# Cross-attention: value projections of the next heads in groups of four, four and five instead of five pairs and a three

### What does this kernel compute?

```python
def _L0_xattn_ref(x, context, w_q, w_kv, w_out, b_out):
    scale = DIM_HEAD ** (-0.5)
    q = (x @ w_q).reshape(b, n, HEADS, DIM_HEAD)
    kv = (context @ w_kv).reshape(b, m, 2, HEADS, DIM_HEAD)
    k, v = (kv[:, :, 0], kv[:, :, 1])
    attn = jnp.einsum('bnhd,bmhd->bhnm', q, k) * scale
    attn = jax.nn.softmax(attn, axis=-1)
    out = jnp.einsum('bhnm,bmhd->bnhd', attn, v).reshape(b, n, INNER)
    return out @ w_out + b_out
```

### Which lines change?

The pairs of value projections at steps 3, 5, 7, 9 and 11 become groups of four at steps 5 and 9, and the tail of the block has five in place of three. No other step moves against its neighbours; the number of every operation stays as it was.

```diff
-    values = {t: ([], [("V", t - 3), ("V", t - 2)]) for t in range(3, MT, 2)}
-    tail = [("SH", 0)] + [("V", t) for t in range(MT - 3, MT)] + first_keys(1)
+    values = {t: ([], [("V", u) for u in range(t - 5, t - 1)]) for t in (5, 9)}
+    tail = [("SH", 0)] + [("V", t) for t in range(8, MT)] + first_keys(1)
     return steps + block(1, join(nxt, values, chain(0, 0)), maxima_of(0), tail)
```

### What did one profiled run look like?

How to read it: one execution, slowest core, us unless ns; L and a number is a source line. 1 busy time by engine, 2 the same in 40 slices (tenths; PEclk the granted TensorE clock), 3 DMA queues, 4 the chain that set the end, 5 groups by cost and what they waited for, 6 DMA issues and landing times. The chain is left out here.

```text
span 1991.4 us, 32747 instructions
## 1 busy us (share of the span) xinstructions
PE 1743.3 (88%) x10682; PEld 1219.5 (61%) x10682; DVE 1165.6 (59%) x2009; ACT 851.1 (43%) x1260; POOL 1321.9 (66%) x725
## 2 busy tenths in 40 slices
PE   7553499999989999999999999999999998648992
PEld 5442376666756666665667666656666664337991
DVE  4787555655565656666655656565665555362444
ACT  3111235444444444454444444444444444424443
POOL 2988417676767756767768667677668677636544
PEclk8776689999999999999999999999999999759996
DMA  6000300000100000010000000200000000032224
GB/s 191 1 22 21 128 1 16 8 22 0 54 22 22 1 24 1 21 51 25 22 1 22 2 22 0 75 1 22 22 1 22 16 0 1 22 112 95 70 70 137
DMA packets 38853, 68.09 MB, mean 34 GB/s; under 512 B 4600, under 2 KB 28544, under 8 KB 37696
## 3 DMA queue, kind: packets, MB, share of 16 engines
q1 hardware_dynamic: 34976, 56.12, 8.4%
q0 software_dynamic: 3744, 10.23, 1.6%
HBM read 52.84 MB, written 13.50 MB: 33 GB/s over the span
## 5 line engine op out<-in xcount | busy, mean ns | idle before, releaser
L1029 POOL TENSOR_TENSOR xa_total<-xa_total,xa_pexp 128x1024 f32<-128x1024 f32 (+1 forms) x352 | 858.5, 2439 | 64.0 <-ACT xa_pexp L970 38.6
L1088 DVE TENSOR_REDUCE xa_parts<-ps_ring 128x1 f32<-128x402 f32 x1024 | 532.3, 566 | 269.6 <-PE ps_ring L915 256.2
L970 ACT ACTIVATE xa_pexp<-ps_s 128x1024 f32<-128x1024 f32 (+1 forms) x416 | 425.9, 1026 | 400.5 <-PE ps_s L870 362.1
L884 PE MATMUL ps_pv<-xa_pexp,xa_v 128*64 128x512 f32 (+1 forms) x1664 | 399.7, 604 | 0.0
L915 PE MATMUL ps_ring<-xa_k_hi,xa_q_hi 64*128 64x402 f32 x1024 | 245.5, 378 | 7.8 <-DVE xa_parts L1088 5.5
L884 PEld LDWEIGHTS ps_pv<-xa_pexp,xa_v 128*64 128x64 f32 (+1 forms) x1664 | 106.1, 136 | 182.1 <-issue 141.3
L870 PE MATMUL ps_s<-xa_q_hi,xa_k_hi 64*128 64x512 f32 (+1 forms) x832 | 202.8, 437 | 3.1 <-DVE xa_k_lo L1076 1.1
L1076 DVE TENSOR_TENSOR xa_k_lo<-ps_ring,xa_k_hi 128x402 fp32r<-128x402 f32 (+1 forms) x128 | 73.6, 575 | 218.6 <-ACT xa_k_hi L981 218.6
L915 PEld LDWEIGHTS ps_ring<-xa_k_hi,xa_q_hi 64*128 64x128 f32 x1024 | 149.5, 186 | 79.4 <-issue 24.0
L1029 POOL TENSOR_TENSOR xa_total<-xa_pexp 128x1024 f32<-128x1024 f32 x32 | 76.3, 2385 | 170.7 <-ACT xa_pexp L970 169.3
L870 PE MATMUL ps_s<-xa_q_neg,xa_row_one 64*128 64x512 f32 (+1 forms) x832 | 180.7, 393 | 0.0
(11 more groups left out here) (269 smaller groups left out, 3007.2 us busy)
## 6 DMA issues: line engine op xcount, KB each, us to landing
wa_raw<-in_pack_a SPq DMA_DIRECT2D x17, 768.0 KB, 4.5
ex_raw<-in_pack_e SPq DMA_DIRECT2D x8, 1024.0 KB, 5.9
ctx_raw<-in_ctxT SPq DMA_DIRECT2D x4, 1601.0 KB, 8.5
wb_raw<-in_pack_b SPq DMA_DIRECT2D x16, 256.0 KB, 2.6
ex_w_hi<-ybuf SPq DMA_DIRECT2D x8, 512.0 KB, 8.5
sa_xT<-in_xT SPq DMA_DIRECT2D x8, 256.0 KB, 6.0
X<-in_x SPq DMA_DIRECT2D x1, 2048.0 KB, 11.4
x_hi<-sa_x1s_hi SPq DMA_DIRECT2D x16, 128.0 KB, 2.1
```

What stands on the lines that cost most here:

```text
L884: ins = nc.tensor.matmul(ps_pv[half(h), :], v[0:m, t, at:at + XD], pexp[0:m, buf, h, :], start=t == 0, stop=t == MT - 1)
L970: nc.scalar.activation(pexp[0:m, buf], ps_s[0:m, (p * MT + t) % 2], ACT.Exp, scale=XD ** -0.5)\
L1029: nc.gpsimd.tensor_tensor(total[p][0:m], first, pexp[0:m, buf], ALU.add).then_inc(s["add_done"], 1)
L1088: nc.vector.tensor_reduce(parts[:, h, q, c:c + 1], ps_ring[:, r, 0:CW], AX.X, ALU.max)\
```

### How fast was the old version?

| what | before |
|---|---|
| median of 3 executions | 1983.94 us (1983.88 to 1987.34) |
| profiled execution, its own time | 1993.13 us |
| profiled execution, its span | 1991.4 us |
| TensorE busy, whole span | 1743.3 us (88%) |
| GpSimd busy, whole span | 1321.9 us (66%) |
| VectorE busy, whole span | 1165.6 us (59%) |
| ScalarE busy, whole span | 851.1 us (43%) |
| value projections' copies by ScalarE | 208, 372 ns each on average |
| GpSimd add of a tile of exponentials | 352, 2439 ns each on average |

### Did it help?

The edit cost 0.61% of the run time.

The changed kernel is slower: 1997.13 us median (1993.03 to 1999.48, 4 runs) against 1983.91 us (1982.83 to 1987.34, 4 runs). The ratio is 1.0061, 95% interval 1.0041 to 1.0082, or some 8 to 16 us.

What follows compares the result with a forecast made beforehand. The prediction took TensorE to bound the cross-attention: 1983.9 us, less 9.5 for three fewer goings in and out per second block in 15 rounds, plus 1.5 for VectorE, gives 1976 us, 8 times in 10 between 1970 and 1984 us.

Steps and rivals of the forecast that it cites:

- TensorE bounds the stretch: Cross-attention, 283.5 to 1637 us: TensorE busy 1331.6 of 1353.5 us, so how tightly its stream is packed sets the time.
- a going in and out of a group: Steps 3, 7, 11 of second blocks: switching to value projections and back costs 0.21 us; three fewer save 9.5 us overall.
- groups of four don't stall in the ring of three banks: Longer groups of value projections: a 0.37 us copy keeps up with 0.71 us per projection, so no stall.
- GpSimd does not hold the next block: End of second block: nine GpSimd adds run until 1094.64 us; block and tail end only 0.6 us earlier, so no hold.
- the allowance for VectorE: Where pairs are taken out, VectorE has less room for the maxima: about 1.5 us taken off the saving.
- The way named to the other side: Three shortened stretches each bring a 0.41 us VectorE wait: 45 cost 18.7 us, about 1993 us; slower by over 0.2%: 0.08.

### Why was the prediction wrong?

The prediction was 1976 us, faster; measured were 1997 us, slower. The main cause is that the pair of value projections at step 7 had covered a slow stretch of VectorE, and without it TensorE waits once in each of 15 rounds, at step 9, before a maximum (a small matmul whose bank VectorE has to reduce before it comes free). From the scores of step 8 to the PV of step 9 (the products with the values) it takes 3.71 in place of 2.41 us, and 15 x 1.30 = 19.5 us. With the pair at step 7 taken away alone the kernel took 2003.5 us beside 1984.6; with the changed kernel's pair put back there it took 1980.7.

- That TensorE bounds the stretch held: it is busy 1331.6 of 1353.5 us before. With the pair at step 7 alone moved to step 9, a round got 1.16 us longer, near the 1.30 lost less the 0.21 saved, so the new wait is paid in full.
- That a going in and out of a group costs some 0.21 us, and that three fewer save 9.5 us in all, held nearly: with only two of the three saved, and no new wait, a round got 0.37 us shorter, 0.19 for each.
- That groups of four don't stall in the ring of three banks held: the group took 3.05 us, 4 x 0.71 and 0.21.
- That GpSimd does not hold the next block held: ScalarE's exponentials waited 31.9 us for its adds, and 33.2 before. But it was asked of GpSimd's own end alone. GpSimd acts through VectorE: with its adds at tiles 4 to 9 cut to one column per head (the row sums then leave those tiles out), the attention product took 0.69 in place of 1.79 us, and scores to PV 2.62 in place of 3.71 us.
- The step that failed is the allowance for VectorE: "I take off about 1.5 us". Waiting for VectorE's reductions cost 19.5 us. The prediction saw that VectorE "gets less room for the maxima where a pair is taken out", but it gave no working for the 1.5 us, and the only price it had was the average wait, 0.41 us in 47 waits. Those are waits of the weight loads for the maxima; the matmuls themselves had waited 5 times, 5.5 us in all. It didn't look at what VectorE does at steps 7 to 9. There the trace of before had the product at 1.81 us, with 0.21 us between VectorE coming free and the next maximum, and a pair of 1.63 us was taken out just in front of it. With 19.5 in place of 1.5 us the same sum gives 1994 us; the measured median is 3 us above that, less than its interval of 8 to 16 us can tell apart.
- The way named to the other side, a short wait for VectorE in each of the three shortened stretches, had the right engine. Its time of 1993 us, 4 us below the measured one, is near by luck: three waits of 0.41 us in a round make some 1.2 us, but what came was one loss of 1.30 us, at step 9 alone. TensorE's own waits for maxima rose by 15, one for each round, so steps 3 and 11 brought none.

Moving a group of maxima from step 8 to ahead of step 6 didn't cure it (1998.2 us): the wait moved from a maximum to a value projection, since VectorE's two slow operations stayed. What remains open is the last 0.21 us of the 1.30, which stays when GpSimd's adds are cut; VectorE's own work is likely, but no run changed it alone.

### What carries over to other kernels?

Filler work on the engine that sets the pace may be hiding another engine's slow stretch. Before moving it, read what the other engines do in exactly that step, and how long each had been free when its next work came; a slack of 0.2 us there is worth more than an average wait over the kernel. Here the pairs at steps 3 and 11 could go (1980.7 us beside 1984.6), and the one at step 7 could not (2003.5).

### What did the hardware show?

An operation of VectorE with both inputs in SBUF stretched until the GpSimd add at work had ended, and the profile counts that as VectorE's busy time, not as a wait: in the blocks shown 1.79 to 1.82 us for the product and up to 2.10 for its low part, against 0.69 with the adds cut short. The end came some 0.55 us after that of the add. The residual add of the same size, with one input in PSUM, took 0.70 us each (two in 1.40) amid the same adds, and the reductions from PSUM kept their 0.5 us each.

The Trainium skill, "SBUF — State Buffer", section "Who interferes with whom", says that a VectorE instruction with two SBUF inputs contends with a GpSimd instruction that reads SBUF, and that one with at most one SBUF input, outside VectorE's two-port modes, does not. This case's traces agree: 1.79 and 0.70 us beside full adds, 0.69 us with the adds cut. The same page of the Trainium skill, section "SBUF: two separate sides", says that whichever of two such instructions starts first holds the shared pair of ports for the whole of it, while the other fully blocks. The product ending 0.55 us behind the add is in line with that.
